# Waits reordered and thinned, activation tables loaded ahead, new instruction orders, and unread products in the last stage of an eight-core gated transformer kernel

### What is the reference?

```python
# x: (16, 256, 128), 16 heads in both attentions
xn = layernorm(x)
s = attention0(xn)            # q, k, v of 1024 channels, softmax over 256 keys, Wo back to 128
g = silu(relu(xn @ w1 + b1) @ w2 + b2)
x = x + s * g
xn = layernorm(x)
s = attention1(xn)            # weights alpha * sign(W), 16 heads of 8 channels
h = gelu(xn @ ternary(W_fc).T, approximate=False)
h = layernorm(h, ln_w, ln_b)
g = silu(h @ ternary(W_proj).T)
x = x + s * g
```

### Which lines change?

Waits: within a step, the wait expected to be met last is put last, and waits that another one, or an earlier step of the same engine, implies are left out. Tables: before the first step of ScalarE that needs another activation table, a 128x1 activation of that function on constants is issued, ahead of that step's waits. Orders: the lists of all four engines, with the PSUM banks of most products, are laid out anew. Unread products: seven products of the last stage get a count behind a star, 18 in all, and so many 128x128 products of the identity with itself are issued into the product's first bank ahead of it, once that bank is free; nothing reads them. The code that issues them stood in the kernel before, with no step that used it.

The diff, cut to its core (the other lists and the same kind of edit in other steps are left out):

```diff
@@ -29,45 +29,45 @@
 TENSOR_ORDER = """
-warm16@ warm17@ x0@0 warm18@ warm19@ warm20@ qk0_1@1 qk0_0@2 qk0_3@3 v0_0@4 qk0_2@5 sc0_1@67 sc0_0@01 qk0_4@2 f0_1@4
-pt3@7 f0_0@5 qk0_5@4 qk0_6@7 sc0_2@21 z0@5 pt0@0 pt2@6 sc0_3@31 pt1@5 pt5@0 sc0_5@64 r0_0@2 v0_1@0 pt4@3 v0_3@2 pt6@7
-pt7@1 sc0_6@03 sc0_4@27 r0_1@1 qk0_7@6 pv0_0@5 pv0_1@1 sc0_7@26 pt9@5 o0_0@4 r0_2@7 pt12@1 pt8@0 pt11@5 pt13@6 x1@3
-cut0@7 v0_2@1 pt14@0 pt10@2 r0_3@6 v1_1@5 pt15@7 qk1_0@3 qk1_1@0 ap0@2 pv0_2@1 pv0_3@6 qk1_3@5 sc1_1@72 sc1_0@30
-f1_1@1 o0_1@ qk1_5@6 sc1_3@75 pt18@3 v1_3@1 pt17@2 qk1_4@4 ut0@0 pt16@3 r1_0@1 qk1_2@2 pt19@0 qk1_6@3 f1_0@1 pt22@4
-v1_2@7 sc1_2@05 z1@2 qk1_7@4 x2@1 pt23@3 pt21@5 sc1_4@62 sc1_6@73 pt20@0 v1_0@1 k2_0@5 pt25@2 sc1_5@40 pv1_0@1 pv1_1@5
-q2_0@6 h2_0@3 pt26@0 k2_1@1 pt29@7 pt28@2 h2_1@4 r1_1@6 pt27@3 q2_1@0 pt24@7 r1_2@1 sc1_7@24 ss2_1@6350 pv1_2@1 o1_0@7
-pt30@5 pt31@4 sh2_1@0 ss2_0@2316 r1_3@5 pv1_3@4 ss2_3@0536 ht2_1@2 ht2_0@1 o1_1@ w2@4 sx2_1@0361 sh2_0@7 ut1@4 z2@2
-sx2_0@6507 sh2_3@4 pw2_1@1 ss2_2@3647 x3@2 pw2_0@0 sx2_3@1574 k3_0@2 ab2_0@0 q3_0@6 q3_1@4 w3@3 sh2_2@5 h3_1@1 h3_0@2
-k3_1@0 pw2_3@6 sx2_2@3475 ss3_1@2061 ss3_0@0724 pw2_2@5 sh3_1@1 ss3_3@3647 ab2_1@5 sx3_1@0137 sh3_0@6 at2@2 ss3_2@3574
-pw3_1@0 sx3_0@6127 sh3_3@3 y2@0 sx3_3@1473 sh3_2@2 pw3_0@5 sx3_2@6421 ut2@0 ht3_1@3 pw3_3@7 ht3_0@6 pw3_2@0 ab3_0@4
-ab3_1@2 z3@1 at3@5 y3@7 ut3@3
+warm16@ warm17@ x0@0 warm18@ warm19@ warm20@ qk0_0@1 qk0_1@2 qk0_2@3 v0_3@4 qk0_3@5 sc0_0@67 sc0_1@01 v0_0@2 v0_1@4
+f0_1@3 qk0_5@7 pt1@5 qk0_4@2 pt3@4 f0_0@1 sc0_2@30 sc0_3@54 z0@2 pt0@1 qk0_7@6 r0_0@4 pt7@2 qk0_6@1 ap0@5 pt6@2 pt2@4
+pt5@0 x1@5 v0_2@2 pv0_0@4 pt4@0 r0_1@1 sc0_4@32 sc0_6@40 sc0_5@71 pv0_1@5 sc0_7@26 pt8@3 v1_1@0 pt10@5 v1_3@7 pt12@3
+pt9@4 f1_1@0 pt13@5 pt14@7 qk1_0@3 o0_0@2 r0_2@4 qk1_1@1 pt15@0 pt11@7 r0_3@5 qk1_4@6 pv0_3@3 pv0_2@4 sc1_1@01
+sc1_0@75 o0_1@ pt19@3 qk1_5@4 cut0@1 pt16@6 ut0@0 qk1_3@7 pt17@2 qk1_2@3 pt18@1 r1_0@5 f1_0@6 sc1_3@02 sc1_2@71 z1@3
+v1_2@6 pt23@2 qk1_6@5 v1_0@3 pt20@0 x2@7 qk1_7@2 pt21@6 pt22@1 q2_0@0 sc1_4@73 sc1_5@64 sc1_6@15 pv1_0@0 pv1_1@7
+pt28@2 pt27@3 pt29@4 k2_0@0 pt26@1 h2_0@5 r1_2@6 h2_1@2 r1_1@3 pt24@4 k2_1@0 pt25@6 q2_1@5 sc1_7@12 pv1_2@4 ss2_1@0653
+o1_0@7 pt31@4 ss2_0@1520 pt30@3 w2@4 sh2_1@6 ht2_1@2 r1_3@3 pv1_3@4 ss2_3@1603 ht2_0@2 o1_1@ sx2_1@5436 sh2_0@2 ut1@1
+z2@7 sx2_0@6023 sh2_3@1 pw2_1@5 sx2_3@4371 x3@0 pw2_0@2 k3_0@6 q3_0@5 q3_1@7 k3_1@1 ss2_2@0234 h3_1@6 ab2_0@5 h3_0@7
+pw2_3@1 w3@4 sh2_2@0 ss3_1@2736*2 sx2_2@5140 ss3_0@6571*6 sh3_1@2*1 pw2_2@4 ss3_3@0371 ab2_1@2 sh3_0@5 sx3_1@4672*3
+at2@0 sh3_3@1*3 ss3_2@7360 sx3_0@2514 pw3_1@3 y2@5 sx3_3@0162 sh3_2@3 pw3_0@7 sx3_2@4563 ht3_1@2 ut2@1 ht3_0@0 pw3_3@6
+pw3_2@3 ab3_0@1 ab3_1@5*1 z3@4 at3@7 y3@6*2 ut3@2
 """.split()
 
...
-        early = sb("early", [P, 1])
+        early = sb("early", [P, 16])
...
+        def last_of(order, *names):
+
+            return max(names, key=order.index)
+
+        def last_bank(order, kind, of, heads):
+
+            return freed(*of(max(heads, key=lambda h: order.index(f"{kind}{h}"))))
+
+        def first_of(*names):
+
+            return min(names, key=tensor_names.index)
+
         block = ctx.enter_context(nc.Block())
...
         def mask_rows(eng, i, s, e):
 
-            eng.wait_ge(*freed(("q", "k")[s % 2] + f"{i}_{s // 2}"))
-            eng.wait_ge(*done("mask0"))
+            if (i, s) == (SEQS, 0):
+                eng.wait_ge(*done("mask0"))
             before = [f"st{j}_{r}" for j in ITEMS1 for r in range(4) if r % 2 == s % 2 and (j, r) < (i, s)]
             if before:
                 eng.wait_ge(*done(before[-1]))
+            eng.wait_ge(*freed(("q", "k")[s % 2] + f"{i}_{s // 2}"))
...
             def scores1(name, i, m):
 
                 u = TOGETHER * m // GROUP
-                pe.wait_ge(*done(f"st{i}_{2 * (u // 2)}"))
-                pe.wait_ge(*done(f"st{i}_{2 * (u // 2) + 1}"))
                 to = room(name)
+                if name == first_of(f"ss{i}_{2 * (u // 2)}", f"ss{i}_{2 * (u // 2) + 1}"):
+                    pe.wait_ge(*done(f"st{i}_{2 * (u // 2)}", f"st{i}_{2 * (u // 2) + 1}"))
                 for t in range(TILES):
...
             def transposed_maxima(name, i, u):
-                for k in range(GROUP):
-                    pe.wait_ge(*freed(*scores_of(i * HEADS + GROUP * u + k)))
-                to, = room(name)
+                to, = room(name)
+                heads = [i * HEADS + GROUP * u + k for k in range(GROUP)]
+                pe.wait_ge(*last_bank(VECTOR_ORDER, "ms", scores_of, heads))
...
             def flipped_scores(name, i, m):
 
                 u = TOGETHER * m // GROUP
+                to = room(name)
                 pe.wait_ge(*freed(f"sh{i}_{u}"))
...
             def weighed_values1(name, i, u):
                 heads = [i * HEADS + GROUP * u + k for k in range(GROUP)]
-                for h in heads:
-                    pe.wait_ge(*freed(*flipped_of(h)))
-                pe.wait_ge(*freed(f"w{i}"))
-                to, = room(name)
+                if name == first_of(*(f"pw{i}_{k}" for k in range(GROUPS))):
+                    pe.wait_ge(*freed(f"w{i}"))
+                to, = room(name)
+                pe.wait_ge(*last_bank(SCALAR_ORDER, "es", flipped_of, heads))
                 for kt in range(TILES):
                     for k, h in enumerate(heads):
...
             def weighed_by_query(name, i, n):
-                for k in range(2):
-                    pe.wait_ge(*freed(f"pw{i}_{2 * n + k}"))
-                to, = room(name)
+                to, = room(name)
+                for w in sorted((f"pw{i}_{2 * n + k}" for k in range(2)), key=tensor_names.index):
+                    pe.wait_ge(*freed(w))
                 for t in range(TILES):
...
-            act.activation(early[:, :], ones[:, 0:1], ACT.Exp).then_inc(table_ready, 1)
+            act.activation(early[:, 0:1], ones[:, 0:1], ACT.Exp).then_inc(table_ready, 1)
 
...
+            set_of = {"ex": ACT.Exp, "es": ACT.Exp, "th": ACT.Exp, "ge": ACT.Gelu}
+            now, n_sets = ACT.Exp, 0
             sums = [(abs_fc[:, :], wfc_raw[:, :]), (abs_proj[:, :], wproj_raw[:, :, :].rearrange("p c d -> p (c d)"))]
             for name in SCALAR_ORDER:
                 kind, n = parts_of(name)
+                if set_of.get(kind, now) != now:
+
+                    now, n_sets = set_of[kind], n_sets + 1
+                    act.activation(early[:, n_sets:n_sets + 1], ones[:, 0:1], now)
                 if kind == "wsh":
...
                 elif kind == "ex":
                     h = n[0]
+                    src, free = taken(act, *scores_of(h))
+                    if h >= RP:
+
+                        act.wait_ge(*made(f"pt{h - RP}"))
                     act.wait_ge(*done(f"mx{h}"))
-                    if h >= RP:
-
-                        act.wait_ge(*made(f"pt{h - RP}"))
-                    src, free = taken(act, *scores_of(h))
...
                     i, g = n
                     h = i * HEADS + GROUP * g
-                    for k in range(GROUP):
-                        dve.wait_ge(*freed(*scores_of(h + k)))
+                    dve.wait_ge(*last_bank(SCALAR_ORDER, "ex", scores_of, range(h, h + GROUP)))
                     dve.reciprocal(row_inv[:, h:h + GROUP, :], row_sum[:, h:h + GROUP, :]).then_inc(own, 1)
...
```

More of the change, by code:

```diff
@@ L44 @@
 """.split()
 SCALAR_ORDER = """
[L47 to L50, removed]
@@ L51 @@
-pc26 pc29 pc28 ge2_1 pc27 rw2_2 pc24 ex31 ex30 pc30 pc31 rc1_3 hh2_1 hh2_0 wc2 es38 es36 es39 es37 es32 es35 es34
-bc2_1 es33 th2 xh3 bc2_0 es47 es45 es44 rw3_0 wc3 es46 ge3_0 ge3_1 es42 es41 es43 es40 bc2_2 es54 es55 es52 es53 tc2
-bc3_1 es49 es51 es50 es48 es61 es60 es63 es62 es56 es57 es58 es59 bc3_0 hh3_1 hh3_0 bc3_2 zr3 tc3 th3
+wsh0 xh0 wsh1 wvh1 wvh0 qh0_0 qh0_1 qh0_2 wsh2 vc0_3 wlh0 wsh3 qh0_3 ex1 vc0_0 vc0_1 ex3 ex2 sg2 qh0_4 sg3 fc0_0 ex0
+sg1 sum0 ex7 zr0 ex6 absp0 pc7 ex5 qh0_6 pc2 pc5 ex4 vc0_2 sg0 qh0_5 th0 pc4 rc0_1 xh1 sum1 qh0_7 ex9 ex8 ex13 ex10
@@ new lines @@
+ex12 pc10 vc1_3 ex14 ex11 fc1_1 pc13 qh1_0 ex15 rc0_2 qh1_1 pc15 pc11 qh1_4 ex19 ex18 ex16 pc19 ex17 pc16 qh1_3 pc17
+qh1_2 fc1_0 qh1_5 ex23 ex22 th1 ex20 pc23 ex21 xh2 pc20 qh1_6 pc21 pc22 rw2_0 qh1_7 ex24 ex25 ex27 ex28 ex29 ex26 pc27
+ge2_0 ge2_1 pc24 rw2_3 rw2_2 rc1_1 ex30 ex31 pc31 pc30 wc2 hh2_1 rc1_3 hh2_0 es39 es38 es36 es37 es35 es33 es34 es32
+es46 xh3 es47 th2 bc2_0 es45 es44 rw3_0 rw3_3 ge3_0 ge3_1 bc2_3 wc3 es40 es41 es42 es43 bc2_2 es54 es53 es55 es52 es49
+es50 es48 bc3_1 es51 es62 es63 es61 es60 es58 es59 es57 es56 bc3_0 hh3_1 hh3_0 bc3_2 zr3 th3
@@ L54 @@
 """.split()
 VECTOR_ORDER = """
[L57 to L65, removed]
+mask0 stat0 var0 hb0 xn0 wsl0 xl0 wsl1 stat1 ql0_0 ql0_1 ql0_2 var1 mx1 mx2 ql0_3 mx3 xn1 fc0_1 mx0 pc1 pc3 ql0_4 wsl3
@@ new lines @@
+mx5 mx7 mx4 iv0_0 mx6 pc0 mean0 rc0_0 scale0 apc0 pc6 wp0 ql0_6 iv0_1 ac0_0 ql0_5 gt0 xl1 mx9 mx8 ql0_7 mx13 mx10
+ac0_1 mx12 pc8 vc1_1 mx14 mx11 pc12 pc9 iv0_2 pc14 mx15 ql1_0 iv0_3 ql1_1 rc0_3 ac0_3 ac0_2 mx19 mx18 mx16 ql1_4 sb0
```

(69 more changed lines are left out.)

### Where does the old version spend its time?

One profiled execution on the slowest core, in us unless ns is written; L12 is line 12 of the kernel. 1 busy time (PEld: TensorE's weight loads), 2 busy tenths in 40 slices (PEclk: granted clock), 3 DMA queues, 4 the chain that ended last, 5 costly groups with the idle time before them and its releaser, 6 DMA issues.

```text
span 146.8 us, 4506 instructions; the slowest of 8 cores (143.9 to 146.8 us)
## 1 busy us (share of the span) xinstructions
PE 128.6 (88%) x1224; PEld 99.1 (67%) x1224; DVE 113.9 (78%) x256; ACT 100.2 (68%) x281; POOL 38.8 (26%) x49
## 2 busy tenths in 40 slices
PE   3989899999999999999999977898796396999840
PEld 4979798885898598989867845586493253445520
DVE  1369999999858768999997798898899879771631
ACT  3249699999999229597997957228699715387530
POOL 6525501010110000111143981700127800142000
PEclk9999999999999999999999999999999855557996
DMA  3999950000000000000000000000000000000001
GB/s 65 273 239 310 279 188 0 4 0 4 2 0 2 4 0 4 0 2 0 7 0 7 0 0 2 4 2 4 0 0 0 4 2 0 4 2 9 26 0 40
DMA packets 2903, 5.48 MB, mean 37 GB/s; under 512 B 320, under 2 KB 1216, under 8 KB 2880
## 3 DMA queue, kind: packets, MB, share of 16 engines
q1 hardware_dynamic: 2448, 4.13, 9.7%
q10 hardware_dynamic: 432, 1.07, 2.9%
HBM read 4.93 MB, written 0.26 MB: 35 GB/s over the span
## 4 chain that ended last, share of the span: by engine, by line
PE 78%; issue 7%; DVE 6%; ACT 4%; POOL 1%; DVEq 0%; ACTq 0%; POOLq 0%
PE psum L468 9%; PE psum L457 9%; PE psum L491 9%; PE psum L635 7%; PE psum L423 5%; PE psum L429 5%; PE psum L424 4%; PE psum L425 4%; PE psum L545 4%; PE psum L602 3%; PE psum L521 3%; PE psum L612 2%; PE psum L622 2%; DVE max_wide L1023 2%; PE psum L646 2%
## 5 line engine op out<-in xcount | busy, mean ns | idle before, releaser
L792 ACT ACTIVATE probs<-psum,neg_max 128x256 f32<-128x256 f32 x64 | 29.9, 494 | 1.9 <-DVE neg_max L1011 1.9
L1011 DVE TENSOR_REDUCE neg_max<-psum 128x2 f32<-128x512 f32 x32 | 20.9, 680 | 1.8 <-PE psum L457 1.5
L1023 DVE TENSOR_REDUCE max_wide<-psum 128x2 f32<-128x512 f32 x32 | 20.3, 685 | 2.1 <-PE psum L602 1.9
L798 ACT ACTIVATE probs_t<-psum 128x512 f32<-128x512 f32 x32 | 16.8, 604 | 5.8 <-PE psum L622 5.6
L468 PE MATMUL psum<-ident,probs 128*128 128x128 f32 x128 | 17.9, 275 | 1.1 <-ACT probs L792 1.1
L370 POOL TENSOR_TENSOR inv_wide<-row_inv,ones 128x256 f32<-128x256 f32 x8 | 5.0, 621 | 46.7 <-DVE row_inv L1030 41.4
L468 PEld LDWEIGHTS psum<-ident,probs 128*128 128x128 f32 x128 | 14.5, 141 | 3.2 <-issue 1.7
L491 PE MATMUL psum<-probs_t,v_rows 128*32 128x256 f32 x256 | 14.8, 381 | 0.7 <-issue 0.7
L792 ACT ACTIVATION_READ_ACCUMULATOR probs<-psum,neg_max 128x1 f32 x64 | 14.4, 226 | 0.0
L737 ACT ACTIVATE probs_t<-psum 128x512 f32<-128x512 f32 x21 | 12.4, 617 | 2.4 <-PE psum L468 2.4
L635 PE MATMUL psum<-probs_t,v_pad 128*32 128x256 f32 x128 | 11.2, 477 | 1.6 <-DVE max_wide L1023 0.8
(11 more groups left out here) (192 smaller groups left out, 319.0 us busy)
## 6 DMA issues: line engine op xcount, KB each, us to landing
wv_raw<-wv ACTq DMA_DIRECT2D x1, 512.0 KB, 6.9
qk_rest_sb<-qk_rest SPq DMA_DIRECT2D x2, 256.0 KB, 7.6
wo_t<-wo SPq DMA_DIRECT2D x1, 512.0 KB, 10.3
wqk_xt<-wqk_t SPq DMA_DIRECT2D x1, 512.0 KB, 11.9
wqk_x<-wqk_rows SPq DMA_DIRECT2D x1, 512.0 KB, 13.6
qk_first_sb<-qk_first ACTq DMA_DIRECT2D x1, 274.0 KB, 4.3
x_rows<-y SPq DMA_DIRECT2D x2, 128.0 KB, 6.2
qk_rest_sb<-qk_rest ACTq DMA_DIRECT2D x1, 256.0 KB, 8.8
```

Source lines behind the costliest of these rows:

```text
L792: last = act.activation(probs[:, h % RP, t, :], src[:, t * TOKENS:(t + 1) * TOKENS], ACT.Exp, bias=neg_max[:, h % RM, t:t + 1], accum_out= ...
L798: act.activation(to, src, ACT.Exp).then_inc(free, 1)
L1011: dve.tensor_reduce(neg_max[:, h % RM, :], src.rearrange("p (t k) -> p t k", t=TILES), AX.X, ALU.max, negate=True).then_inc(own, 1)
L1023: dve.tensor_reduce(max_wide[:, unit1(i, u) % 2, :, at], src.rearrange("p (t k) -> p t k", t=TILES), AX.X, ALU.max, negate=True).then_inc( ...
```

### What were the times without the change?

| what | value |
|---|---|
| time, median of 3 | 148.78 us (148.03 the lowest) |
| profiled execution, its own time | 148.32 us |
| its span on the slowest core, core 3 | 146.8 us |
| spans of the 8 cores | 143.9 to 146.8 us |
| PE / PEld busy | 128.6 us (88%) / 99.1 us (67%) |
| DVE / ACT / POOL busy | 113.9 (78%) / 100.2 (68%) / 38.8 us (26%) |
| chain that ended last, by engine | PE 78%, issue 7%, DVE 6%, ACT 4%, POOL 1% |

### What was expected?

The prediction took TensorE to bound the kernel through layer 0, and summed clock, tables, waits, unread products' cost and orders: 148.78 - 1.8 - 1.0 - 0.6 + 0.4 - 0.3 = 145.5 us, between 143.2 and 148.2 us.

### What happened to the run time?

Change in run time: -4.2%.

The changed kernel takes 142.78 us (median of four runs, 142.57 to 142.95; two more took 142.48 and 141.57 us) against 148.88 us for the kernel before: a ratio of 0.958, 95% interval 0.951 to 0.966, 6.1 us less. The 148.88 us is the median of four runs, one of which took 294.73 us; without it, it is 148.78 us.

The account below looks back on a forecast made before the run.

Parts of the forecast that it names:

- the waits: Waits left behind the last arrival, a small part of the chain's about 10 us of "issue": estimated gain 0.6 us.
- Layer 0 is bound by TensorE: Through layer 0 PE is busy 128.6 us of the 146.8 us span; reordering there saves only the few idle gaps.
- the stages behind: Where layer 1 begins and in the last stage, with one item's chain left: the room for gain lies there.
- The tables: Loading ahead hides most of the 1.28 us load before the first probabilities after Gelu, -1.0 us, little of the others.
- The clock: Unread products fill last-stage idle time and keep some or all of the slowest core's 2.7 us clock loss: -1.8 us.
- The row of warm-up products: Profile row of 36 warm-up products in 6.70 us, read as 0.19 each, so 18 unread ones cost 3.3 us.
- Two terms of the sum: Unread products: 1.8 us gained by the clock, against 0.4 us lost where some of them delay the chain.
- The orders: New order of the engines' lists: worth little more than zero, since each list only moves work, -0.3 us.
- The way to a slower kernel that the prediction named: New order and products delay ready chain work, clock falls anyway, 3.3 us land on the end: 152.1 us; slower by over 2%: 0.06.

### Why was the prediction wrong in size?

**The main cause is the passage of waits through TensorE's queue, and the prediction gave it almost nothing.** It put the waits at 0.6 us, as a small part of the 7% of the chain called "issue". With TensorE's new waits alone the kernel took 143.62 us (one run) against 148.42 us, 4.8 of the 6.1 us; with the new waits of all engines 143.3 and 143.4 us. The kernel before sent 590 waits through TensorE's queue, 294 of them past 80 us. With the new ones it is 503 and 213. (The kernel after, with all its changes, has 519.) In the traces two waits that follow each other on TensorE start 0.106 us apart, so the 81 fewer past 80 us are 8.6 us of queue time by this estimate. Of these, 3.6 us showed when the same products of the list were compared: those of the run's fastest core started 0.3 us earlier than those of core 2 of the kernel before at 7 us, and 3.9 us earlier at 136 us. Two thirds of the gain stay when no wait is left out and only the late ones come last (144.8 and 145.2 us), which fits that those ahead then pass while the late one is awaited. The other way round, a second, met wait ahead of each step of TensorE, 196 in all, cost the changed kernel 2.6 us on a core with a mean clock of 0.995. Most of what the waits bring arises past 110 us: between the products at 84 and 110 us, where the granted clock is 1.00 on every core, TensorE's new waits alone bring 1.7 us and those of all engines 2.0 us, on each of the eight cores.

The Trainium skill, Perfetto Trace Analysis, section Identifying Dependency Chains, says that an instruction waiting on several engines may have EventSemaphore instructions inserted ahead of it. The trace agrees: six EVENT_SEMAPHORE instructions, from the kernel's own waits, stand ahead of one group of weighed values in the kernel before. The first of them is for the result that came last, at 129.40 us; the group starts at 130.16 us.

**Layer 0 is bound by TensorE: right.** The prediction said that only idle gaps could be saved there. With TensorE's new waits alone the lead of the products over the kernel before stays at 0.2 to 0.5 us from 7 to 91 us. The gain comes from the stages behind, as the prediction also said. TensorE is not wholly insensitive to waits in layer 0: the 196 added ones cost 0.9 us between 20 and 80 us.

**The tables were under-sized.** The prediction had 1.0 us for the load of 1.28 us behind 1.62 us of idle time. Alone, the early tables gave 2.3 us, ratio 0.985 (0.976 to 0.994): 2.0 us of it between 84 and 92 us, on all eight cores, with the two loads for Gelu and back. It had counted one of them and little of the other. The Trainium skill, ScalarE: Activation LUTs, section What ACT_TABLE_LOAD costs, has about 1283 ns for the load and about 1380 ns of drain on top of it, 2.66 us for every switch. The trace agrees with the first (1.28 us) and not with the second: the load at 79.54 us is followed by the Gelu at 80.83 us, and after the change a load starts 0.01 us behind the end of ScalarE's work before it. The measurement decides.

**The clock: the mechanism is there, the price is not.** The prediction gave the unread products 1.8 us of clock and charged 0.4 us for them. They do hold the clock, a mean of 0.978 with them against 0.956 without. But the kernel after without them took 141.1 to 142.4 us, ratio 0.956 (0.949 to 0.962), against 0.958 (0.951 to 0.966) with them. The first mistake was to price the clock by the slowest core of one execution, 2.7 us behind core 2. Product by product, cores 5 and 6 of the same execution, with clocks of 0.946 and 0.943, lose only 0.8 us to core 2 (0.975) past 110 us, where the slowest core, core 3, loses 2.0 us; their other 1.0 and 1.3 us were there at 20 us. The second was the cost. The row of warm-up products, 36 in 6.70 us, counts matrix instructions, two to a product (the list has 21 such products, the trace 42 such instructions), so that a product took 0.37 us there and not 0.19, and 18 of them 6.7 us and not 3.3. Measured, the 18 unread ones take 5.5 to 6.8 us of TensorE, and six of them stand with 2.56 us in the chain of the slowest core. Two terms of the sum, 1.8 and 0.4 us, should have been equal.

**The orders: right that they are worth little.** It had 0.3 us of gain. Alone the new orders took 149.09 us against 148.34 us, ratio 1.003 (0.999 to 1.007).

**The parts don't add up, and need not.** Waits alone 5.0 us and tables alone 2.3 us make 7.3 us, the two together 5.7 us. The intervals of the ratios, some 1.3 us either way, leave room for that by themselves, but half of it is seen in the products. Between those at 84 and 92 us the waits alone bring 1.0 us, the tables alone 2.0 us and both together 2.2 us, on all eight cores. The way to a slower kernel that the prediction named, all 3.3 us of unread products on the path with the clock falling all the same, did not come: the products brought about as much as they cost.

**What the page could have told.** The kernel before has gaps of 0.5 us put down to "issue" ahead of steps with five or six waits. One look at the records in such a gap, with the time at which the data was ready beside it, gives both the price of a wait and the fact that all but the first were met. The prediction took a small part of 10 us of issue time without pricing one wait.

### What carries over to other kernels?

Count the waits ahead of each step of TensorE and look whether its queue is ahead of its work there: where it is not, each met wait behind the late one delays the step by its passage (0.1 us here), so leave implied ones out and put the one that comes last at the end. Load a ScalarE table ahead of the wait of its first user, and count both switches of a pair. Price a low clock by what cores at the other level gain in the same stretch, not by the gap between the slowest core and the others, and take unread products off again as a test, since they can cost what they give. Before a row of the profile is used as a price, look whether it counts instructions or products.

### What did the runs show of the hardware?

- Semaphore waits that follow each other in a queue start 0.106 us apart on TensorE (the median of 182 pairs in the kernel before), 0.069 us on VectorE (230 pairs) and 0.055 us on ScalarE (181 pairs). TensorE's are the dearest, and the profile counts them as no busy time: they appear as "issue".
- 196 added waits that asked for nothing new cost 2.6 us on a core whose mean clock was 0.995, 0.9 us of it in a stretch in which TensorE had work nearly throughout.
- A switch of the activation table takes 1.29 us from the start of the load to that of the next activation, in all five loads of each core, before and after.
- A granted clock raised from 0.956 to 0.978 on average by 18 unread products did not shorten the kernel. The products took 5.5 to 6.8 us of TensorE, and the rest of its work some 2 us less.
